# Fills of the transposes' bank set at other places, slice 3 sorted, and cross units of the last slices summed by GpSimd

## The edit

In slices 2 and 4 and in slice 3 some fills stand at other units of the schedule, the gathers may run 64 units ahead in place of 40, and slice 3 is sorted like those before it (`SORTED = 4`). The cross units behind position `POOL_FROM` (five in slice 6 and all eight of slice 7) are no longer summed by ScalarE and VectorE: GpSimd, behind its gathers, adds the upper half of each cell of 64 products to the lower half, six times (widths 32, 16, 8, 4, 2, 1), for both banks at once, and the last step writes the sums to `zb`. VectorE waits for GpSimd before it writes a product slot again, and the last turned sums wait for all of GpSimd's. `LAST_MIXED = False` leaves the order of slice 7 as it was.

```diff
@@ -17,7 +17,7 @@
 RING = 12
 XRING = 2 * PACKS
 
-GATHER_AHEAD = 40
+GATHER_AHEAD = 64
 TRING = 3
 ARING = 7
 
@@ -49,6 +49,7 @@
      [(3, 0), (3, 1), (5, 4)] + [(5, f) for f in range(4)]),
 )
 NCELLS = 7
+FOLDS = 6
 CW = NCELLS * EMBED
 GROUP_SUMS = 2 * 2 * NCELLS
 
@@ -102,7 +103,7 @@
 
         return sorted(batch + cross + feature, key=last_pack)
     mixed = [x for n in range(NC) for x in (cross[n], feature[2 * n], batch[n], feature[2 * n + 1])]
-    if t < TILES - 1:
+    if t < TILES - 1 or LAST_MIXED:
         return mixed
 
     return [x for n in range(NC) for x in (cross[n], batch[n], feature[n])] + feature[NC:]
@@ -115,7 +116,8 @@
     return F_UNITS[u][0] if kind == "F" else CROSS_UNITS[u][0]
 
 
-SORTED = 3
+SORTED = 4
+LAST_MIXED = False
 UNITS = [x for t in range(TILES) for x in units_of(t)]
 COUNT = {unit: n + 1 for n, unit in enumerate(UNITS)}
 TILE_DONE = [NU * (t + 1) for t in range(TILES)]
@@ -137,16 +139,23 @@
 
 def vector_sums(unit):
     kind, t, u = unit
-    if kind == "B":
+    if kind == "B" or pool_sums(unit):
         return ()
     return (0, 1) if u % VSTEP == 0 or t < EARLY else (1,)
 
 
+def pool_sums(unit):
+    kind, t, u = unit
+    return kind == "C" and COUNT[unit] > POOL_FROM
+
+
 VSTEP = 4
+POOL_FROM = 6 * NU + 12
 EARLY = 1
 SIDE = [x for x in UNITS if x[0] != "F"]
 NTH = {unit: n for n, unit in enumerate(SIDE)}
 
+POOL_COUNT = {x: n + 1 for n, x in enumerate(unit for unit in SIDE if pool_sums(unit))}
 VECTOR_COUNT = {x: n + 1 for n, x in enumerate((*unit, n) for unit in SIDE for n in vector_sums(unit))}
 
 
@@ -161,12 +170,13 @@
     if t in PAIRS_AT:
         pairs = [(p, p + 1) for p in range(base + GROUP, base + PACKS, 2)]
         return [(packs, begin + n) for packs, n in zip(groups[:1] + pairs, PAIRS_AT[t])]
-    if t == 3:
-        return [(packs, begin + n) for packs, n in zip(groups, (-12, -4, 2, 12))]
+    if t in GROUPS_AT:
+        return [(packs, begin + n) for packs, n in zip(groups, GROUPS_AT[t])]
     return [(packs, begin + (g - 2) * 8 - 4) for g, packs in enumerate(groups)]
 
 
-PAIRS_AT = {1: (-5, -2, 1, 4, 8, 13, 17), 2: (-6, -2, 1, 4, 8, 13, 17)}
+GROUPS_AT = {3: (-6, -3, 4, 10), 4: (-19, -12, -4, 4)}
+PAIRS_AT = {1: (-5, -2, 1, 4, 8, 13, 17), 2: (-6, -2, 1, 4, 8, 12, 20)}
 FILLS = [(at, packs) for t in range(TILES) for packs, at in fills_of(t)]
 FILL_OF = {p: j for j, (_, packs) in enumerate(FILLS) for p in packs}
 
@@ -220,7 +230,7 @@
             units += 1
             if banks and (units % 8 in HALF_AT or x[1] < EAGER):
                 out.append(banks.pop(0))
-            if x[0] != "F":
+            if x[0] != "F" and not pool_sums(x):
                 banks += [("sum", *x, n) for n in range(2) if n not in vector_sums(x)]
         else:
             if x[0] == "turn":
@@ -292,7 +302,8 @@
         gathered = [sem(f"gathered{s}") for s in range(RING * GROUP)]
         prep_done, prep_copied = sem("prep_done"), sem("prep_copied")
         t_done, prod_done, summed, z_copied = sem("t_done"), sem("prod_done"), sem("summed"), sem("z_copied")
-        scalar_summed, vector_summed = sem("scalar_summed"), sem("vector_summed")
+        scalar_summed, vector_summed, pool_summed = sem("scalar_summed"), sem("vector_summed"), sem("pool_summed")
+        folded = sem("folded")
         layer_done, layer_copied = sem("layer_done"), sem("layer_copied")
         y_stored = [sem(f"y_stored{n}") for n in range(2)]
 
@@ -342,6 +353,22 @@
                         raw[:, n % RING, begin:begin + EMBED], None, tables[2 * k + f],
                         bass.IndirectOffsetOnAxis(ap=ids_sb[:, t, 2 * k + f:2 * k + f + 1], axis=0),
                     ).then_inc(gathered[n % RING * GROUP + at], 16)
+
+            for unit in POOL_COUNT:
+
+                cells, begin = side_cells(unit)
+                products = prod_a[:, NTH[unit] % ARING].rearrange("p n (c w) -> p (n c) w", w=EMBED)
+                pool.wait_ge(prod_done, COUNT[unit])
+                for step in range(FOLDS):
+                    width = EMBED >> step + 1
+                    if step:
+                        pool.wait_ge(folded, (POOL_COUNT[unit] - 1) * (FOLDS - 1) + step)
+                    if step < FOLDS - 1:
+                        out, done = products[:, :, 0:width], folded
+                    else:
+                        out, done = zb[:, unit[1], begin:begin + 2 * cells].unsqueeze(2), pool_summed
+                    nc.gpsimd.tensor_tensor(out, products[:, :, 0:width], products[:, :, width:2 * width],
+                                            ALU.add).then_inc(done, 1)
 
         @block.scalar
         def _(act):
@@ -453,9 +480,11 @@
                 if n >= ARING:
 
                     there = [SCALAR_COUNT[(*SIDE[n - ARING], bank)] for bank in range(2)
-                             if bank not in vector_sums(SIDE[n - ARING])]
+                             if (*SIDE[n - ARING], bank) in SCALAR_COUNT]
                     if there:
                         dve.wait_ge(scalar_summed, max(there))
+                    if pool_sums(SIDE[n - ARING]):
+                        dve.wait_ge(pool_summed, POOL_COUNT[SIDE[n - ARING]])
                 dve.wait_ge(t_done, COUNT[unit])
                 return prod_a[:, n % ARING], t_ps[:, TURN_OF[unit] % TRING]
 
@@ -582,6 +611,8 @@
             def turn_sums(q):
                 pe.wait_ge(prep_copied, PREP_COUNT["turn", q] - 1)
                 pe.wait_ge(scalar_summed, tile_sums(2 * q + 1, SCALAR_COUNT))
+                if q == QUARTERS - 1:
+                    pe.wait_ge(pool_summed, len(POOL_COUNT))
                 pe.wait_ge(vector_summed, tile_sums(2 * q + 1, VECTOR_COUNT))
                 if q == 0:
                     pe.wait_ge(dense_in, 16)
```

## The computation

```python
e = jnp.stack([tbl_0[ids[:, 0]], tbl_1[ids[:, 1]], ..., tbl_31[ids[:, 31]]], axis=1)
# _L0_rec_ref(x=e, kernel), kernel: (64, 496, 64)
iu, ju = jnp.triu_indices(FIELDS, k=1)
p = x[:, iu, :]
q = x[:, ju, :]
z = jnp.einsum('bpe,fpe,bpf->bp', p, kernel, q)
h = jnp.concatenate([z, dense_ctx], axis=1)
h = jnp.maximum(h @ W_top1 + b_top1, 0.0)
h = jnp.maximum(h @ W_top2 + b_top2, 0.0)
y = h @ W_top3
```

## Baseline

| what | value |
|---|---|
| median of three runs | 428.91 us (427.84 to 428.93) |
| profiled execution, its own time | 428.72 us |
| its span in the trace | 426.6 us |
| TensorE matmul busy | 392.2 us (92%) |
| VectorE busy | 343.5 us (81%) |
| ScalarE busy | 331.4 us (78%) |
| GpSimd busy | 242.5 us (57%) |
| mean granted TensorE clock | 0.988 |

### Its profile

How to read it: one execution, slowest core, us unless ns; L and a number is a source line. 1 busy time by engine, 2 the same in 40 slices (tenths; PEclk the granted TensorE clock), 3 DMA queues, 4 the chain that set the end, 5 groups by cost and what they waited for, 6 DMA issues and landing times.

```text
span 426.6 us, 12100 instructions
## 1 busy us (share of the span) xinstructions
PE 392.2 (92%) x4144; PEld 271.0 (64%) x4144; DVE 343.5 (81%) x438; ACT 331.4 (78%) x2552; POOL 242.5 (57%) x260
## 2 busy tenths in 40 slices
PE   0587799899999999969999999999999999999997
PEld 0354466566665677737776667776776776656865
DVE  0148889899989898848989989989989998999800
ACT  1256524799799969874997999797979999999913
POOL 5777777777777777765666666666657630000000
PEclk9999999999999999969999999999999999999999
DMA  8791111511111111110111111111111100000000
GB/s 267 259 332 27 30 27 28 176 28 30 26 29 28 29 28 29 27 29 16 26 24 26 25 27 23 24 24 26 24 20 28 26 18 2 0 2 2 2 2 0
DMA packets 12755, 19.16 MB, mean 45 GB/s; under 512 B 6036, under 2 KB 6296, under 8 KB 12568
## 3 DMA queue, kind: packets, MB, share of 16 engines
q0 software_dynamic: 8192, 8.40, 10.0%
q1 hardware_dynamic: 2592, 8.29, 5.4%
q10 hardware_dynamic: 1912, 1.71, 1.3%
HBM read 18.39 MB, written 0.00 MB: 43 GB/s over the span
## 4 chain that ended last, share of the span: by engine, by line
PE 62%; ACT 16%; DVE 12%; issue 4%; POOL 3%; DMA 2%; ACTq 1%; DVEq 0%
PE t_ps L537 19%; ACT prod_a L387 15%; PE z_ps L607 11%; PE t_ps L567 11%; PE t_ps L554 6%; PE prep_ps L622 5%; DVE prod L445 4%; PE prep_ps L578 3%; POOL raw L341 3%; DVE prod_a L465 3%; PE prep_ps L669 3%; DVE prod_a L484 3%; PE t_ps L622 2%; DVE zb L471 2%; DMA raw<-tbl,ids_sb 1%
## 5 line engine op out<-in xcount | busy, mean ns | idle before, releaser
L387 ACT ACTIVATE prod_a<-prod_a 128x64 f32<-128x64 f32 x1232 | 295.0, 245 | 39.6 <-DVE prod_a L500 32.3
L341 POOL DMA_INDIRECT raw<-tbl,ids_sb x256 | 242.3, 946 | 104.5 <-issue 54.9
L387 ACT ACTIVATION_READ_ACCUMULATOR prod_a<-prod_a 128x1 f32 x1232 | 235.7, 191 | 0.0
L445 DVE TENSOR_TENSOR prod<-t_ps,xt 128x1024 f32<-128x1024 f32 x128 | 155.0, 1216 | 20.4 <-PE t_ps L537 19.3
L537 PEld LDWEIGHTS t_ps<-xt,k_sb 64*128 64x128 f32 x2048 | 131.0, 191 | 35.5 <-issue 15.9
L537 PE MATMUL t_ps<-xt,k_sb 64*128 64x128 f32 x2048 | 144.2, 282 | 3.0 <-DVE prod L445 2.7
L465 DVE TENSOR_TENSOR prod_a<-t_ps,raw 128x1024 f32<-128x1024 f32 x64 | 77.9, 1217 | 22.4 <-PE t_ps L567 21.4
L567 PE MATMUL t_ps<-k_sb,xt 64*128 64x512 f32 x256 | 74.4, 655 | 6.9 <-DVE prod_a L500 3.4
L484 DVE TENSOR_TENSOR prod_a<-t_ps,raw 128x768 f32<-128x768 f32 (+2 forms) x96 | 62.7, 681 | 19.9 <-PE t_ps L554 19.6
L554 PE MATMUL t_ps<-k_sb,xt 64*128 64x384 f32 (+4 forms) x448 | 64.1, 401 | 0.7 <-ACT xt L363 0.7
L607 PE MATMUL z_ps<-prod,sel_sb 128*32 128x256 f32 x1024 | 63.1, 388 | 0.0
(11 more groups left out here) (28 smaller groups left out, 77.3 us busy)
## 6 DMA issues: line engine op xcount, KB each, us to landing
raw<-tbl,ids_sb POOLq DMA_INDIRECT x256, 2.5
k_sb<-kmat SPq DMA_DIRECT2D x4, 768.0 KB, 5.3
k_sb<-kmat SPq DMA_DIRECT2D x4, 512.0 KB, 6.2
k_sb<-kmat SPq DMA_DIRECT2D x4, 448.0 KB, 4.7
k_sb<-kmat SPq DMA_DIRECT2D x4, 256.0 KB, 5.9
w_sb<-w ACTq DMA_DIRECT2D x1, 1024.0 KB
w_sb<-w ACTq DMA_DIRECT2D x1, 512.0 KB
ids_sb<-ids SPq DMA_DIRECT2D x1, 128.0 KB, 2.5
```

The source lines that it names most:

```text
L341: nc.gpsimd.indirect_dma_start(raw[:, n % RING, begin:begin + EMBED], None, tables[2 * k + f], bass.IndirectOffsetOnAxis(ap=ids_sb[:, t, 2 ...
L387: last = nc.scalar.activation(product, product, ACT.Copy, accum_out=zb[:, unit[1], at:at + 1])
L445: nc.vector.tensor_tensor(prod[:, own].rearrange("p n (m b) -> p (n m) b", b=P), t_ps[:, slot].rearrange("p n (m b) -> p (n m) b", b=P), x ...
```

## Timing with the edit

Faster: a run takes 1.9% less time than it did.

The changed kernel took 420.59 us (median of eight runs, 419.11 to 420.94) against 428.72 us for the kernel before beside it (427.84 to 429.27): 8.1 us less, ratio 0.9807 with a 95% interval of 0.9793 to 0.9821. The prediction was 423.4 us with a range of 418.5 to 428, so the direction and the range held, and the gain came out half as large again as forecast (8.1 us in place of 5.5).

A forecast was written before the change was run, and what follows sets the result against it. TensorE was taken as the limit over most of the span. From 428.9 us, 4 us came off for the stall at slice 3 and 1.5 us for slice 7, giving 423.4 us, between 418.5 and 428.

The forecast's parts named there:

- What bounds the kernel: Over most of the span TensorE is the limit, busy 92% of the time; gains only where it stands still or runs slowly.
- The stall near 182 us: Start of slice 3: TensorE waits for ScalarE's copy of a fill; sorting and earlier fills bring back 4 us.
- The size of that term: Start of slice 3: stall worth 6 us at most, 4 us come back; slice 4 may keep part.
- GpSimd's sums: Slice 7, 375 to 395 us: GpSimd takes over thirteen cross units from VectorE and ScalarE, counted as 1.5 us.
- GpSimd fast enough: Slice 7: 1,008 elements a partition in six steps should stay under the 5 us or so between two cross units.

## Afterwards

### Why the prediction was right in direction and too small

**The main cause.** The schedule counts 256 units, 32 to a slice of the batch, and sets the fills (transposes into one PSUM bank, which they share with turned sums and pieces of the dense layers) between units. Before the change two fills stood at the same unit, 108: the last fill of slice 3 and the first of slice 4. TensorE did the first, then waited 3.24 us, because ScalarE had to copy it out before the second and had sums of products queued ahead of the copy. TensorE's granted clock fell from 2.4 to 1.2 GHz before the wait was over. The change put the two at units 106 and 109. With those two numbers alone moved, and nothing else of the change, the kernel took 423.27 us against 429.2 us, 5.9 us less of the 8.1 us that the whole change gave. With the whole change made but the two fills put at one unit again, a wait of 1.85 us came back and the kernel took 423.22 us in place of 420.59 us.

**What bounds the kernel: right.** The prediction said that TensorE is the limit nearly everywhere and that only places where it stands still or runs slowly can give time back. From unit 136 in slice 4 to unit 200 in slice 6 the changed kernel neither gained nor lost against the one before: by the traces its lead was 6.6 us at both.

**The stall near 182 us: found, its cause misread.** The prediction saw that TensorE waited for ScalarE's copy of a fill behind a queue of sums. It put the cost down to slice 3's mixed order, which leaves few units between a fill and its first use, and credited the sorting. That step failed. The row showed only that TensorE waited for the copy, and not which instruction of TensorE was waiting. It was the next fill, in need of the bank, and not a unit in need of the data: the schedule has the first fill's data used 4 units later, where the prediction took about two, and the second's 22 units later. With slice 3 sorted and nothing else changed, both fills still stood at one unit, a wait of 1.77 us and a half clock behind it stayed, and the kernel took 425.73 us against 429.2 us. The sorting shortened ScalarE's queue at that point and so the wait; it did not remove it. With the two fills apart the sorting shows no gain of its own: from unit 96, where slice 3 begins, to unit 136 the kernel with all of the change but GpSimd's sums gained 5.9 us in its trace, and the one with only the two fills moved, slice 3 still mixed, gained the same.

**The size of that term: the stall priced right, its share too small.** The prediction valued the stall at 6 us at most and took 4 us of it back, expecting slice 4 to keep a part. These stretches of the kernel before hold the end of the wait and the slow work behind it (stretch, length, busy time and instructions of TensorE's matmuls, its weight loads, VectorE, ScalarE and GpSimd, granted clock, DMA share, GB/s):

```profile
184.61:185.84 1.23, 0.00 (x0) 0.00 (x0) 0.02 (x1) 1.18 (x7) 0.93 (x2) 0.50 0.09 27
185.84:191.44 5.60, 5.59 (x36) 2.42 (x40) 1.23 (x1) 3.36 (x24) 3.83 (x5) 0.50 0.11 23
```

The granted clock was at half for 6.8 us, but the first 1.2 us of these fell in the wait and cost nothing more. The 5.6 us of work at half rate lost 2.8 us, so the stall cost 3.24 and 2.8, or 6.0 us. Moving the two fills alone gave 5.9 us, in the trace and in the timed runs. (The prediction's own parts, 3.2, 2.5 and 0.7 us, add up to 6.4 us, because the first 0.8 us behind 185 us are counted as idle and at half rate too.) What failed in size is the share: slice 4 kept no part of it, since all of it hung on one pair of fills. The fall of the clock cost nearly as much as the wait itself.

The Trainium skill, page "TensorE: Matmul & The Clock Gate" (Part 1), says that an array that has been idle runs at 1.2 GHz and is back at 2.4 GHz once it has been kept busy. The trace of the kernel before agrees: 0.50 behind the wait, 1.00 from 195 us on.

**A term that the sum did not have.** The prediction named two places, and there was a third one. The sums of slices 0 and 1 are turned by TensorE at unit 80 through the same bank, and a fill of slice 2 stood at unit 81, so TensorE waited there for ScalarE's copy as well. The change set that fill at 84, and slice 3's first fill from 84 to 90. First the kernel before, then the kernel after:

```profile
139.77 0.66 PE L591 MATMUL prep_ps<-ident_sb,zb 128*128 128x128 f32 x4
142.35 0.44 PE L578 MATMUL prep_ps<-ident_sb,raw 128*128 128x128 f32 x2 [0.86 <-ACT zbt L370]
```

```profile
143.65 0.44 PE L607 MATMUL prep_ps<-ident_sb,raw 128*128 128x128 f32 x2
```

The wait of 0.86 us is gone in all three traces with the new fills of slice 2 (the changed kernel, the same without GpSimd's sums, and the same with its two fills at one unit) and stands in the other five. At unit 96, the end of slice 2, those three kernels are 0.6 us ahead and the others 0.0 us. No run moved these fills alone, so their worth in timed runs is not shown. Together with the 5.9 us this makes the 6.5 us that the whole change without GpSimd's sums gained in its trace; timed, that kernel took 422.29 us against 428.39 us, 6.1 us less.

**GpSimd's sums: right, and slightly undersized.** The prediction counted 1.5 us, a little more than the 1.3 us in which TensorE stood still in slice 7, and held the larger relief of VectorE and ScalarE to be off the path. The traces give 1.7 us, whether the sums are added to the old fills or taken away from the new ones; timed, the sums with the old fills took 426.4 us against 428.39 us, 2.0 us less. What handing the sums to GpSimd removes is TensorE's wait for VectorE: without that TensorE waits twice in slice 7, 1.3 us in all, for a multiplication of VectorE, and with it not at all. In the traces each of these two places gives 0.6 us, and one more near 338.9 us of the kernel before, in slice 6, where no idle time is listed, gives 0.55 us: there too its chain of waits runs through VectorE and a reduction, and that of the changed kernel through TensorE alone. The chain of waits of the kernel before has a reduction between the multiplications that TensorE waited for; the changed kernel's chain in the same part of slice 7 has none. Before (start us, us, what):

```profile
376.38 0.20 DVE prod_a L500
376.57 0.13 DVE zb L471
376.70 0.38 issue
377.08 1.22 DVE prod L445
378.31 0.04 issue
```

After:

```profile
368.86 0.20 DVE prod_a L529
369.06 1.14 DVE prod L472
370.20 0.04 issue
```

The line of `zb` is the reduction; with the issue behind it, it puts 0.5 us between two multiplications, and the chain after goes straight from one to the next. VectorE lost 16 reductions, 10.8 us by their mean, and ScalarE 80 cell sums; of all that 1.7 us reached the end, because elsewhere TensorE was full and had no use for it.

**GpSimd fast enough: right.** The prediction estimated that six adds stay under the 5 us or so between two cross units. They took 3.6 us in the trace, from 368.01 to 371.65 us (GpSimd in order of time):

```profile
368.01 3.34 POOL L370 TENSOR_TENSOR prod_a<-prod_a 128x512 f32<-128x512 f32 x5 [1.06 <-DVE prod_a L494]
371.43 0.22 POOL L370 TENSOR_TENSOR zb<-prod_a 128x16 f32<-128x16 f32 x1
371.61 3.35 POOL L370 TENSOR_TENSOR prod_a<-prod_a 128x512 f32<-128x512 f32 x5
```

It had no gather left by then (the last began at 322.0 us, in the kernel before at 346.3 us) and mostly waited for the next product; here one unit's adds begin where those of the last end, so little room is left. The last add began at 387.8 us, and TensorE's last turned sums, at 398.09 us, waited for ScalarE and not for it.

**Left open.** That the gathers run up to 64 units ahead moved nothing in the traces up to unit 200; whether GpSimd's sums would come too late with 40 was not tried. Why 0.6 us and not 0.86 us of the wait in slice 2 reached the end of that slice is open too.

### What to carry to other kernels

List every user of a shared buffer by its place in the schedule, across the borders of slices too, where two formulas meet: two uses at one place turn a hidden copy into a wait, and moving one of them beside a third does the same (with a fill put beside a piece of the dense layers 1.64 us of wait came back), and so can two uses one unit apart (0.86 us). When a wait ends with a copy, look which instruction was waiting before blaming the consumer of the data. Price a stall of TensorE as the wait plus half of the slow work that may follow it (3.24 and 2.8 us here; slow clock inside the wait is not charged again), and price relief of the other engines by TensorE's waits in that stage, not by the busy time removed.

### What the runs showed of the hardware

How long the clock stays at half does not follow the length of the wait closely. In the kernel before, with 3.24 us of waiting, it was at half for 6.8 us, 5.6 of them at work; with the same 3.24 us, GpSimd's sums and the old fills, for 3.4 us (0.66 in one stretch of 5 us); with 1.77 us, slice 3 sorted alone, for 3.4 us (0.90 and 0.76); and with 1.85 us, in the changed kernel with its two fills at one unit, not at all. In the kernel before it fell while TensorE still waited, with slice 3 sorted alone 0.8 us after TensorE had begun to work again. An edit that leaves a wait as it was can so seem to win or lose 1 us in a single profile, as the second of these did.

GpSimd's add of two halves with 512 results on 128 partitions took 1.26 us, and one with 16 results 0.216 us. Its six steps took 3.6 us from the first's start to the last's end for both banks of a unit, 2.7 times the two reductions of 0.674 us that VectorE would need.

The Trainium skill, page "GPSIMD Engine Reference" (section 3.1), gives 4,497 ns for a fp32 add of 2,048 elements by `tensor_tensor`, from which 1.12 us would be the estimate for 512; the trace shows somewhat more.
